# Moving the 128-row tiles in the order of an expert stage

**Profiler page.** How to read it: one execution, slowest core, us unless ns; L and a number is a source line. 1 busy time by engine, 2 the same in 40 slices (tenths; PEclk the granted TensorE clock), 3 DMA queues, 4 the chain that set the end, 5 groups by cost and what they waited for, 6 DMA issues and landing times. The chain is left out here.

```text
span 973.5 us, 23050 instructions
## 1 busy us (share of the span) xinstructions
PE 847.8 (87%) x7352; PEld 804.5 (83%) x7352; DVE 647.8 (67%) x2149; ACT 526.6 (54%) x1284; POOL 625.7 (64%) x538
## 2 busy tenths in 40 slices
PE   3969899899997839995579999999999999999995
PEld 2859898898997738984359999999999999999994
DVE  3167866777678474987946666666666666667663
ACT  1222213312233134669847777777777778777773
POOL 6777777777777600100046687878878788787886
PEclk9957555665567658998579999999999999999998
DMA  7438557375574439981947465964866475333444
GB/s 243 137 81 261 184 156 238 120 237 185 155 258 135 137 87 265 245 261 33 229 160 209 79 155 109 252 148 92 226 158 152 88 189 112 56 59 59 63 58 46
DMA packets 100749, 148.82 MB, mean 153 GB/s; under 512 B 13459, under 2 KB 80454, under 8 KB 98614
## 3 DMA queue, kind: packets, MB, share of 16 engines
q1 hardware_dynamic: 61446, 85.48, 28.4%
q0 software_dynamic: 38208, 51.88, 27.0%
q10 hardware_dynamic: 1008, 10.34, 2.9%
HBM read 109.33 MB, written 38.33 MB: 152 GB/s over the span
## 5 line engine op out<-in xcount | busy, mean ns | idle before, releaser
L1030 ACT ACTIVATE Hs<-bank,U 128x256 bf16<-128x256 f32 (+1 forms) x432 | 211.0, 488 | 115.7 <-PE bank L835 115.7
L603 POOL DMA_INDIRECT out<-Hs,id_s x135 | 222.9, 1651 | 63.2 <-issue 47.6
L565 POOL DMA_INDIRECT ev_g<-in_word_emb,ids_i x192 | 189.6, 987 | 58.5 <-issue 57.0
L582 POOL DMA_INDIRECT blob<-xtab_d,id_g x135 | 142.4, 1055 | 123.4 <-DVEq L1416 82.2
L1440 DVE TENSOR_TENSOR Hs<-Hs 128x512 bf16<-128x512 f32 (+1 forms) x216 | 142.3, 659 | 112.1 <-ACT Hs L1031 111.0
L1031 ACT ACTIVATE Hs<-bank,U 128x256 f32<-128x256 f32 (+1 forms) x432 | 213.5, 494 | 0.0
L850 PE MATMUL bank<-U,Hs 128*128 128x192 bf16 x810 | 199.8, 247 | 0.0
L852 PE MATMUL bank<-U,Hs 128*128 128x192 bf16 x810 | 198.7, 245 | 0.0
L851 PE MATMUL bank<-U,Hs 128*128 128x192 bf16 x810 | 198.4, 245 | 0.0
L831 PE MATMUL bank<-wst,U 128*128 128x256 bf16 (+1 forms) x432 | 115.4, 267 | 4.2 <-DVE wst L1427 4.2
L832 PE MATMUL bank<-wst,U 128*128 128x256 bf16 (+1 forms) x432 | 115.3, 267 | 0.0
(11 more groups left out here) (230 smaller groups left out, 1642.8 us busy)
## 6 DMA issues: line engine op xcount, KB each, us to landing
U<-blob_d SPq DMA_DIRECT2D x22, 771.0 KB
U<-blob_d SPq DMA_DIRECT2D x22, 672.0 KB
adj_s<-in_adj SPq DMA_DIRECT2D x48, 256.0 KB, 8.2
ev_g<-kpad_d SPq DMA_DIRECT2D x24, 512.0 KB, 5.8
wst<-in_wsrc SPq DMA_DIRECT2D x8, 1344.0 KB
blob_d<-blob ACTq DMA_DIRECT2D x7, 1443.0 KB, 5.5
xtab_d<-U SPq DMA_DIRECT2D x4, 1552.0 KB, 16.2
out<-Hs SPq DMA_DIRECT2D x4, 1536.0 KB, 12.8
```

What stands on the lines that cost most here:

```text
L565: pool.indirect_dma_start(ev_g[:, p, j, b, :], None, t["word_emb"], bass.IndirectOffsetOnAxis(ap=ids_i[:, 1 + j, i * Q + b:i * Q + b + 1], ...
L582: pool.indirect_dma_start(xg_f[:, q % RX, h, :], None, xtab_d, bass.IndirectOffsetOnAxis(ap=id_g[:, c:c + 1], axis=0)).then_inc(xg_in[q % ...
L603: pool.indirect_dma_start(out, bass.IndirectOffsetOnAxis(ap=id_s[:, c:c + 1], axis=0), yo[:, q % RY, h, :], None, compute_op=ALU.add).then ...
L1030: f(hh[w][:, d, 0:width(q)], ps, ACT.Gelu, bias=bi[:, d:d + 1])
```

**Timings so far.**

| what | value |
|---|---|
| median of 3 runs | 977.04 us (974.06 to 980.79) |
| the profiled execution's own time | 975.75 us |
| its span | 973.5 us |
| busy PE, POOL, DVE, ACT | 87%, 64%, 67%, 54% |
| expert stage, first up matmul to end of the span | 504.6 to 973.5 us |
| weight loads issued in the stage | 22 of each kind (771.0 KB and 672.0 KB) |

**Reference program.**

```python
B, S, H, F, E, TOP_K = (4, 512, 192, 768, 8, 2)
xf = x.reshape(-1, x.shape[-1])
router_logits = jnp.einsum('th,eh->te', xf, Wr)
topk_vals, topk_idx = jax.lax.top_k(router_logits, TOP_K)
routing_weights = jax.nn.softmax(topk_vals, axis=-1)
h = jnp.einsum('th,efh->etf', xf, Wi) + bi[:, None, :]
h = jax.nn.gelu(h, approximate=False)
expert_out = jnp.einsum('etf,ehf->eth', h, Wo) + bo[:, None, :]
...
gathered = jnp.take_along_axis(expert_out, topk_idx[:, :, None], axis=1)
out = jnp.einsum('tk,tkh->th', routing_weights, gathered)
```

**Change tried.** The order of the tiles is changed and nothing else. A single tile becomes tile 0, and the next ones come behind 8, 16, 24, 32 and 40 full tiles in place of 10, 18, 26, 34 and 41. The last three stay behind 48, 55 and 63. Which block holds which rows is as before; only the time at which a block is worked on differs.

```diff
-SINGLE_AFTER = (3, 10, 18, 26, 34, 41, 48, 55, 63)
+SINGLE_AFTER = (0, 8, 16, 24, 32, 40, 48, 55, 63)
```

**Forecast.** The prediction took TensorE to bound the expert stage, with GpSimd nearly as full. Gains of 1.2 + 0.5 + 0.5 + 0.5 less 1 for weight waits were put at about 2 us: 975.0 us, range 971.0 to 979.5.

**Effect.** New time over old: 0.9962, so close to no change.

| what | before | after |
|---|---|---|
| median | 977.39 us of 17 runs (974.06 to 980.79) | 973.79 us of 17 runs (970.56 to 976.13) |
| ratio, 95% interval | | 0.9962 (0.9949 to 0.9976) |
| the profiled execution's own time | 975.75 us | 975.81 us |
| its span | 973.5 us | 973.6 us |

The kernel is 3.6 us faster, yet the two profiled executions are equally long. Both are single draws, and the profile of after entered the expert stage late: its first gather begins at 499.88 us, against 498.24, though nothing ahead of it was changed. In the eight profiles of this study that point lies between 497.83 and 500.50 us. So the traces are compared here by times counted from that first gather.

What follows compares the result with a forecast made beforehand.

Steps and rivals of the forecast that it cites:

- TensorE sets the pace and its early gain reaches the end: Expert stage: TensorE works almost without a gap; GpSimd sometimes waits for its results until 882.96 us, so early gains reach the end.
- One gather in place of two starts the chain 1.2 us sooner: Stage start: a single tile 0 needs one gather, not two, so the chain begins about 1.2 us sooner.
- Half-size copies and transposes save 0.5 us: Stage start, tile 0: half-size copies and transposes were to save about 0.5 us more.
- One wait of 0.5 us at a single tile goes: Middle of the expert stage: one TensorE wait at a single tile, about 0.5 us, was to go.
- The clock, 1 to 1.5 us with half a chance: First matmuls: shorter idle time may keep the clock up, winning 1 to 1.5 us; counted as 0.5 at half a chance.
- A wait of about 1 us for tile 2's weights: Ahead of tile 2: half as long down matmuls hide less of its weight load, so TensorE may wait about 1 us.
- Loads that miss their tiles at four or five expert changes, 1 to 2 us each, as the way to a slower result: Expert changes: late weight loads cost 1 to 2 us each, giving about 981 us; slower by over 1% had chance 0.04.

**Why the prediction came true, and where its steps were wrong.**

**The cause.** The kernel got 3.6 us faster (977.39 to 973.79 us, ratio 0.9962) because tile 0 is a single one (128 rows in place of 256), so that TensorE starts on the stage sooner. With only the first single tile moved it took 972.07 us against 976.1 (ratio 0.9958, 0.9944 to 0.9972); with only the other five moved 975.83 us (0.9997, 0.998 to 1.0013). At an equal clock the moved first tile brings tile 7, which has the same work ahead of it in either order, forward by 1.35 to 1.9 us: with about 3.4 us at half clock (1.2 in place of 2.4 GHz) it comes 48.05, 48.22 and 48.54 us behind the first gather with a full tile 0 and 46.68 with a single one; with about 6.8 us, 48.84 and 47.49. The rest is put in the main down to the clock, and this is argued more than shown. All four traces with a full tile 0 have 3.4 or 6.8 us at half clock there; of the four with a single tile 0, two have none. With both effects together, tile 7 comes after 48.4 us on the mean of the four traces with a full tile 0 and after 46.1 of the four others, 2.3 us sooner; the measured gain has an interval of 2.3 to 5.0. With a single tile 0, tile 7 comes 47.49, 46.68 and 45.40 us behind the first gather with 6.8, 3.4 and 0 us at half clock. With 32 more idle matmuls ahead of the stage the orders lie only 1.3 us apart by medians (974.34 and 973.06 us).

The Trainium skill, "TensorE: Matmul & The Clock Gate", section "What's actually happening", has the engine at 1.2 GHz when it was idle and at 2.4 GHz when it was busy, and calls the moment of the change variable from run to run. The traces here agree: TensorE ran at half clock behind idle gaps of 2.75 to 3.65 us (five traces) and not behind one of 0.93 us, but behind gaps of 1.76 and 1.77 us once not at all and once for 3.4 us.

**Forecast: about 2 us faster, 975.0 us, most likely within 1%.** It was 3.6 us (973.79 us), in the range of 971.0 to 979.5 and within 1%, but nearly twice the forecast gain, of which the width of the range took care. The terms as written add up to 1.7 us, which was rounded up to 2. Term by term:

- *TensorE sets the pace and its early gain reaches the end.* Right in what came out, wrong in its ground. GpSimd's wait at 882.96 us was taken for a wait for TensorE's result. The result of that tile had been ready at 866.73 us, 16.2 us earlier; GpSimd was far behind, not in step. The gain came through because GpSimd loses its backlog in the last five tiles, which have only scatters: it began the scatter of tile 70 1.1 us behind the result before, and 0.3 after. That made the profiled execution of before 0.8 us longer at its end; a second trace of the same order, with 32 more idle matmuls ahead of the stage, had 0.3 there and lost nothing. Removing seven gathers in the middle brought the same 0.3 and 0.9992 (0.9975 to 1.0009) of the time, so the backlog is not what the 3.6 us are, though about 1 us of it is not excluded.
- *One gather in place of two starts the chain 1.2 us sooner.* Mis-sized. The split of the rows began 3.96 us behind the first gather before, and 3.72 after (3.61 with the first tile moved alone): 0.2 to 0.35 us. The second gather's issue time of about 1.2 us was counted, but the lone first gather takes 3.5 to 3.7 us to land in three of four traces, nearly as long as the two together.
- *Half-size copies and transposes save 0.5 us.* About right: from the start of the split to the first up matmul it was 2.40 us before and 1.68 with the first tile moved alone, 0.7 us.
- *One wait of 0.5 us at a single tile goes.* A little too high: waits of 0.29 and 0.37 us at and behind the old place went, and one of 0.30 us for tile 2's rows came, so 0.36 us are left.
- *The clock, 1 to 1.5 us with half a chance.* Right in kind as far as the traces go, and in line with two of four of them. The step from 3.4 us at half clock to none is worth 46.68 - 45.40 = 1.3 us, as forecast; that from 6.8 us to none is worth 2.1, which was not foreseen.
- *A wait of about 1 us for tile 2's weights.* Did not come. The load was issued at 510.35 us, and tile 2's up matmuls began at 515.97, right behind the copy of their rows, which ended at 515.92. With 32 more idle matmuls and no half clock, they began 0.35 us behind the copy in place of 0.05, so there the load may have cost 0.3 us. Tile 1 is a full tile, and its up matmuls hide the load. The loads fell from 22 to 21 of each kind, two of them in either order ahead of the first up matmul.
- *Loads that miss their tiles at four or five expert changes, 1 to 2 us each, as the way to a slower result.* It did not come in that number, but the mechanism is real. In the profile of after TensorE began tile 46, right behind a single one, 0.3 us later behind the copy of its rows than elsewhere. In the changed order with 32 more idle matmuls it waited 1.03 us at tile 19, right behind a single one too, until 7.1 us after the load was issued, with all else that it needs ready. The order of before, with the same idle matmuls, had such a wait of 1.18 us at tile 17, with no single tile beside it.

The two terms that were wrong by about 1 us, the gather and the weights, have opposite signs and nearly cancel. That is luck, and it is why the sum still came out near the gain at an equal clock plus half a chance of the clock.

**What to carry to other kernels.**

A small first unit can shorten the start of a pipelined stage; price it by the time from the first issue to the first consumer, not by issue times. Before an engine's short wait is read as a sign that it keeps in step with another, look up when the thing that it handles was ready. Where two profiles are as long as each other and the medians are not, count from the start of the stage that was changed.

**What the runs showed of the hardware that was not expected.**

- A lone indirect gather of 128 rows had landed for its consumer after 3.72, 3.61, 3.51 and once 2.64 us; two gathers one behind the other after 3.95 to 4.1 us.
- The stretch at half clock at the start of the stage came as about 3.4 us (four traces), 6.8 us (two) or not at all (two). A gap of 1.77 us was followed by 3.4 us of it, one of 1.76 us by none.
- In the kernel before GpSimd ran up to 18.3 us behind, and over 10 us behind from tile 28 to tile 65, some 235 us, and the one sign of a cost in its trace is 0.8 us at the end; it caught up over the last five tiles, where it has scatters alone. The landing waits of scatters exist for a reason that the Trainium skill, "DMA: Bandwidth & Descriptors", section "Rules for kernel authors", gives: an accumulating DMA reads its destination and writes it later, and one must wait for the earlier DMA's semaphore. No run here took such a wait away.
- The weights of one expert for `up_tile` (771.0 KB) had landed for TensorE within 4.5 us of their issue at the start of the stage, and seem to have taken 7.1 and 8.3 us in the two traces with a wait of over 1 us at an expert change (the profile names no releaser there, but the rows and the gelu were ready).

Open: how often the clock stays up in executions without a profile, and why the order of before gains no more from the longer row of idle matmuls. Of the 3.6 us, 1.35 to 1.9 are shown directly at an equal clock; the clock accounts for up to 2.1 us more in single traces, and its mean share was not measured. Nor was the mean cost of a backlog left at the end, 0.8 us in one trace and none in another of the same order.
